# A two-layer graph network on one core: the second half of each pair is turned by DMA instead of TensorE

## The diff under test

In rows 1 to 6 all four exponential tiles of a pair are split into unmasked f16 parts. The direct tiles are these parts times the kept adjacency (f16 0 or 1); the parts are also turned by DMA, two tiles at a time, and the turned tiles are the turned parts times the adjacency of the mirrored group, which is now loaded in the direct layout. TensorE's block transposes of these rows go. The unit vectors and layer 1's input are turned straight from SBUF, not by way of DRAM, and `unitT` has a block-major layout. The first mask group of layer 1 is loaded in row 6 in place of row 4.

```diff
-MGROUP0_STEP = 4
+MGROUP0_STEP = 6
-        unitT_hi = sb("unitT_hi", [P, KD, N], F16)
+        unitT_hi = sb("unitT_hi", [P, NB, KD, P], F16)
...
-                    load_turned(a, b, 3 - m, slot)
+                    load_direct(b, a, m - 2, slot)
...
-            def store_units(g):
+            def turn_units(g):
+                sync.wait_ge(unit_hi_ready, g + 1)
                 sync.wait_ge(unit_ready, g + 1)
-                sync.dma_start(unit_dram[g].rearrange("h (b p) d -> p h b d", p=P), unit_of(g)).then_inc(unit_stored[g], 16)
-
-            def load_unitT(g):
-                sync.wait_ge(unit_stored[g], 16)
                 for half, to in enumerate((unitT_hi, unitT_lo)):
-                    sync.dma_start_transpose(to[:, :, g * GW:(g + 1) * GW], unit_dram[g, half]).then_inc(unitT_loaded[g], 16)
+                    sync.dma_start_transpose(to[:, g * GB:(g + 1) * GB].rearrange("p b k i -> p (b k) i"),
+                                             unit_of(g)[:, half].rearrange("p b d -> p (b d)")).then_inc(unitT_loaded[g], 16)
...
-            def turn_far(a, b):
+            def turn_far(a, b, part):
...
+                    sync.dma_start_transpose(far_turned[:, h, 2 * part:2 * part + 2].rearrange("p r (s i) -> p (r s) i", s=GB),
+                                             far_parts[:, h, 2 * part:2 * part + 2].rearrange("p r i -> p (r i)")).then_inc(far_loaded[part], 16)
...
@@ SyncE: pair_far(a, b) @@
...
-                    sync.wait_ge(prob_ready, t0 + 2 * m + 2)
+                    sync.wait_ge(kept_ready, 4 * k + m + 1)
...
+                    if m == 0:
+                        turn_far(a, b, 0)
                     sync.wait_ge(mask_ready, u0 + m + 1)
...
+                    if m == 1:
+                        turn_far(a, b, 1)
...
@@ ScalarE: pair_far(a, b) @@
...
-                for r in range(2):
-                    exponentials(t0 + r, c0 + r, f0 + r, r, GB)
+                for r in range(GB):
+                    exponentials(t0 + r, c0 + r, f0 + r, r, GB, 0, GB * (k - 1) + r + 1 if n else None)
                     high(r)
-                unit_kept(u0, 0, 2 * k + 1)
-                for r in range(2, GB):
-                    exponentials(t0 + r, c0 + r, f0 + r, r, GB)
-                    heads(t0 + r, r)
-                unit_mask((u0 + 1) % 4, 2, 16 * ((u0 + 1) // 4))
-                heads(t0 + 4, 0)
-                heads(t0 + 5, 1)
-                unit_blocks(u0 + 2, 0)
-                unit_kept(u0 + 3, 2, 2 * k + 2)
+                    if r in (1, 2):
+                        unit_kept(u0 + r - 1, r - 1, 4 * k + r)
+                unit_kept(u0 + 2, 2, 4 * k + 3)
+                unit_kept(u0 + 3, 3, 4 * k + 4)
...
@@ VectorE: pair_far(a, b, between), the new loop @@
+                for r in range(GB):
+                    if r % 2 == 0:
+                        keep_unit(r // 2)
                     damping(a, b * GB + r, c0 + r, f0 + r, r)
+                    low(r)
+                    if n:
+                        block_copied(b - 1, r, t0 - GB + r)
+                    dve.wait_ge(kept_ready, 4 * k + r // 2 + 1)
+                    dve.wait_ge(far_lo_ready, GB * k + r + 1)
+                    masked_parts(t0 + r, r, kept(r // 2)[:, r % 2 * GW:(r % 2 + 1) * GW], far_parts[:, 0, r, :], far_parts[:, 1, r, :], lambda ap: ap)
+                    beside()
+                keep_unit(2)
+                keep_unit(3)
+                beside()
+                dve.wait_ge(kept_ready, 4 * k + 4)
+                for x in range(GB):
+                    dve.wait_ge(far_loaded[x // 2], 32 * (k + 1))
+                    masked_parts(t0 + GB + x, x, kept_block(x), halved(far_turned[:, 0, x]), halved(far_turned[:, 1, x]), halved)
+                    beside()
...
-            def block_scores(r, f):
-
-                pe.wait_ge(exp_ready, f + 1)
-                for x in range(GB):
-                    ins = pe.transpose(score_ps(r)[:, x * P:(x + 1) * P], expo[:, r, x * P:(x + 1) * P], ident[:, :])
-                ins.then_inc(score_done, 1)
```

More of the change, by code:

```diff
@@ L92, in scores_before @@
 def scores_before(a):
-    return GB * a + STEP_TILES * pairs_before(a) - 2 * far_before(a)
+    return GB * a + STEP_TILES * pairs_before(a) - GB * far_before(a)
 def heads_before(a):
-    return GB * a + STEP_TILES * pairs_before(a) - 4 * far_before(a)
+    return GB * a + STEP_TILES * (pairs_before(a) - far_before(a))
 class Steps:
@@ L152, in z_lo_of, with x1_half_of @@
             return big16[:, g, GB * AUG:GB * (AUG + D)].rearrange("p (b d) -> p b d", d=D)
+        def x1_half_of(g, h):
+            return big16[:, g, h * GB * D:(h + 1) * GB * D]
         def x1_hi_of(g):
-            return z_hi_of(g)[:, :, 0:D]
+            return x1_half_of(g, 0).rearrange("p (b d) -> p b d", d=D)
         def x1_lo_of(g):
-            return z_lo_of(g)
-        unitT_hi = sb("unitT_hi", [P, KD, N], F16)
-        unitT_lo = sb("unitT_lo", [P, KD, N], F16)
+            return x1_half_of(g, 1).rearrange("p (b d) -> p b d", d=D)
+        unitT_hi = sb("unitT_hi", [P, NB, KD, P], F16)
+        unitT_lo = sb("unitT_lo", [P, NB, KD, P], F16)
         feat = sb("feat", [P, G, GB * (AUG + D)], F16)
@@ L189, in gnn_program @@
         w_comb_sb = setup_w[:, 2 * KD * D:4 * KD * D].rearrange("p (k n) -> p k n", k=2 * KD)
-        early_x1T = mgroup[:, 1, :].bitcast(F16).rearrange("p (g h k i) -> p g h k i", g=EARLY, h=2, k=KD)
+        far_all = mgroup[:, 1, :].bitcast(F16).rearrange("p (t h r i) -> p t h r i", t=2, h=2, r=GB)
+        far_parts, far_turned = far_all[:, 0], far_all[:, 1]
         norm_bc = sb("norm_bc", [P, 2, GW], F32)
@@ L206, in gnn_program, with kept, kept_block @@
         mixw = rows
[L207 to L216, removed]
+        def kept(m):
+            return prob[:, m, :].bitcast(F16)
+        def kept_block(x):
+            return work[:, 6 * GW:8 * GW].bitcast(F16).rearrange("p (s i) -> p s i", s=GB)[:, :, x * P:(x + 1) * P]
         def halved(ap):
@@ L284, in x1T_of @@
         def x1T_of(g, h):
[L285 to L286 removed]
+            return (unitT_hi, unitT_lo)[h][:, g * GB:(g + 1) * GB]
         sync_passed, act_passed, dve_passed = sem("sync_passed"), sem("act_passed"), sem("dve_passed")
@@ L307, in gnn_program @@
         unitT_ready = sem("unitT_ready")
-        unit_stored = [sem(f"unit_stored{g}") for g in range(G)]
         unitT_loaded = [sem(f"unitT_loaded{g}") for g in range(G)]
@@ L345, in gnn_program @@
         far_lo_ready = sem("far_lo_ready")
-        far_loaded = sem("far_loaded")
+        far_loaded = [sem(f"far_loaded{part}") for part in range(2)]
         kept_ready = sem("kept_ready")
@@ L354, in gnn_program @@
         x1_ready = sem("x1_ready")
-        x1h_stored = sem("x1h_stored")
-        early_x1T_loaded = [sem(f"early_x1T_loaded{g}") for g in range(EARLY)]
         x1T_loaded = [sem(f"x1T_loaded{g}") for g in range(G)]
@@ L454, in _ @@
             load_unit(0, 1, 1, 3)
[L455 to L459, removed]
+            for g in range(1, PROMPT - 1):
+                turn_units(g)
             def load_norms(a):
@@ L491, in pair @@
                         store_turned(a, b, m // 2, slot)
-            def turn_far(a, b):
+            def turn_far(a, b, part):
                 k = far_before(a) + b - a - 1
[L496 to L500, removed]
+                masked = tiles_before(a)[0] if b == a + 1 else tiles_before(a)[0] + GB + (b - a - 1) * STEP_TILES - 2 + 2 * part
+                sync.wait_ge(far_hi_ready, GB * k + 2 * part + 2)
+                sync.wait_ge(far_lo_ready, GB * k + 2 * part + 2)
+                sync.wait_ge(prob_lo_ready, masked)
                 for h in range(2):
-                    sync.dma_start_transpose(far_turned(h).rearrange("p r (s i) -> p (r s) i", s=GB),
-                                             far_parts[:, h].rearrange("p r i -> p (r i)")).then_inc(far_loaded, 16)
+                    sync.dma_start_transpose(far_turned[:, h, 2 * part:2 * part + 2].rearrange("p r (s i) -> p (r s) i", s=GB),
+                                             far_parts[:, h, 2 * part:2 * part + 2].rearrange("p r i -> p (r i)")).then_inc(far_loaded[part], 16)
             def pair_far(a, b):
-                t0 = tiles_before(a)[0] + GB + (b - a - 1) * STEP_TILES
+                k = far_before(a) + b - a - 1
                 u0 = tiles_before(a)[2] + 2 + (b - a - 1) * 4
@@ L520, in pair_far, with turn_x1, masks_stored @@
                     else:
-                        store_turned(a, b, 3 - m, slot)
-                if b < G - 1:
-                    turn_far(a, b + 1)
+                        store_direct(b, a, m - 2, slot)
+                    if m == 1:
+                        turn_far(a, b, 1)
             def load_mgroup(ig, slot):
                 sync.dma_start(mgroup[:, slot, :].bitcast(U8), mask_spill[ig].rearrange("p b i -> p (b i)")).then_inc(mgroup_loaded[slot], 16)
-            def store_x1(a):
+            def turn_x1(a):
```

(179 more changed lines are left out.)

21 lines of the change are left out of this document (3 added, 18 removed).

## The program it belongs to

```python
def layer0(x, adj, W):                       # x 4096x256, adj 4096x4096 int32
    Wh = x @ W.T
    norms = norm(Wh, axis=1, keepdims=True)
    sim = Wh @ Wh.T / (norms * norms.T + 1e-8)
    sim = where((adj > 0) | eye(N), sim, -inf)
    return softmax(sim, axis=1) @ Wh
def layer1(x, adj, ...):
    mask = (adj > 0)
    agg = mask @ x / max(mask.sum(1), 1)
    both = concat([x @ W_self + b_self, agg @ W_nb + b_nb])
    return relu(both @ W_comb + b_comb)
x = layernorm(x + layer0(x, adj, W))
x = layernorm(x + layer1(x, adj, ...))
```

## Baseline

| | before |
|---|---|
| time, median of 3 | 878.36 us (876.25 to 879.7) |
| the profiled execution | 876.79 us, span 875.0 us |
| TensorE busy | 855.9 us, 98% |
| VectorE busy | 585.5 us, 67% |
| ScalarE busy | 374.8 us, 43% |
| DMA | 146.89 MB, 62.1% of 16 engines' span |
| TensorE clock granted | 0.999 of full |

### One profiled run, no edit

How to read it: one execution, slowest core, us unless ns; L and a number is a source line. 1 busy time by engine, 2 the same in 40 slices (tenths; PEclk the granted TensorE clock), 3 DMA queues, 4 the chain that set the end, 5 groups by cost and what they waited for, 6 DMA issues and landing times.

```text
span 875.0 us, 18251 instructions
## 1 busy us (share of the span) xinstructions
PE 855.9 (98%) x6871; PEld 685.3 (78%) x6871; DVE 585.5 (67%) x1336; ACT 374.8 (43%) x619; POOL 66.5 (8%) x177
## 2 busy tenths in 40 slices
PE   8999999999999999999999999989999999999997
PEld 6867777777777777777777777768888888888886
DVE  2777887879767797778878878889525333333333
ACT  4867656656556565555656556554210000000000
POOL 2400000000000000000000000011101110001101
PEclk9999999999999999999999999999999999999999
DMA  7997685567777777798879699865753303321300
GB/s 201 276 218 193 178 220 151 151 169 209 188 175 213 206 206 191 179 229 209 209 201 232 181 221 318 207 173 140 201 89 133 115 19 109 115 87 47 115 19 19
DMA packets 209566, 146.89 MB, mean 168 GB/s; under 512 B 123473, under 2 KB 187234, under 8 KB 208450
## 3 DMA queue, kind: packets, MB, share of 16 engines
q1 hardware_dynamic: 209282, 145.28, 62.1%
q0 software_dynamic: 192, 0.41, 0.2%
HBM read 95.83 MB, written 28.85 MB: 142 GB/s over the span
## 4 chain that ended last, share of the span: by engine, by line
issue 81%; PE 10%; POOL 5%; DVE 2%; ACT 1%; POOLq 1%; DMA 0%; DVEq 0%; SPq 0%; ACTq 0%
PE ps L1355 3%; POOL rstd L656 3%; POOL var_eps L654 2%; PE ps L1446 1%; PE ps L1448 1%; PE ps L1447 1%; PE ps L1386 1%; PE ps L1388 1%; PE ps L1387 1%; ACT mask L724 1%; PE ps L1440 1%; DMA feat<-xT 0%; ACT prob_hi L719 0%; DVE feat L873 0%; DVE work L1025 0%
## 5 line engine op out<-in xcount | busy, mean ns | idle before, releaser
L1446 PE MATMUL ps<-feat,prob_hi 128*128 128x257 f16 x1024 | 280.7, 274 | 4.0 <-DVE prob_lo L1032 3.9
L1448 PE MATMUL ps<-feat,prob_lo 128*128 128x257 f16 x1024 | 279.7, 273 | 0.0
L1447 PE MATMUL ps<-feat,prob_hi 128*128 128x256 f16 x1024 | 278.7, 272 | 0.0
L1635 PE MATMUL ps<-big,mgroup 128*128 128x257 f16 x992 | 219.2, 273 | 0.0
L1636 PE MATMUL ps<-big,mgroup 128*128 128x256 f16 x992 | 219.2, 273 | 0.0
L719 ACT ACTIVATE prob_hi<-work 128x512 f16<-128x512 f32 x172 | 106.6, 628 | 104.4 <-DVE work L992 42.1
L1032 DVE SCALAR_TENSOR_TENSOR prob_lo<-work,prob_hi 128x512 f16<-128x512 f32 x172 | 117.2, 686 | 22.6 <-ACT prob_hi L719 20.9
L1446 PEld LDWEIGHTS ps<-feat,prob_hi 128*128 128x128 f16 x1024 | 99.8, 97 | 30.3 <-DVE prob_lo L1032 5.4
L1447 PEld LDWEIGHTS ps<-feat,prob_hi 128*128 128x128 f16 x1024 | 100.4, 98 | 24.7
L712 ACT ACTIVATE work<-ps 128x512 f32<-128x512 f32 (+2 forms) x144 | 79.2, 552 | 74.2 <-PE ps L1388 70.7
L1448 PEld LDWEIGHTS ps<-feat,prob_lo 128*128 128x128 f16 x1024 | 99.5, 97 | 13.4
(11 more groups left out here) (142 smaller groups left out, 995.6 us busy)
## 6 DMA issues: line engine op xcount, KB each, us to landing
adj_sb<-adjT SPq DMA_DIRECT2D x128, 512.0 KB, 4.5
mask_spill<-mask SPq DMA_DIRECT2D x128, 128.0 KB, 4.0
mgroup<-mask_spill SPq DMA_DIRECT2D x8, 2048.0 KB, 8.0
xres<-x SPq DMA_DIRECT2D x8, 512.0 KB, 5.8
x1h_dram<-big SPq DMA_DIRECT2D x16, 256.0 KB, 5.5
out<-rows SPq DMA_DIRECT2D x32, 128.0 KB, 1.7
feat<-xT SPq DMA_DIRECT2D x7, 512.0 KB, 6.8
unit_dram<-feat SPq DMA_DIRECT2D x7, 512.0 KB, 4.5
```

What stands on the lines that cost most here:

```text
L1446: pe.matmul(acc(D + 1), prob_hi[:, s, cols], feat_hi_of(g)[:, r, 0:D + 1], start=start, stop=False)
L1447: pe.matmul(acc(D), prob_hi[:, s, cols], feat_lo_of(g)[:, r, :], start=False, stop=False)
L1448: return pe.matmul(acc(D + 1), prob_lo[:, s, cols], feat_hi_of(g)[:, r, 0:D + 1], start=False, stop=stop)
L1635: pe.matmul(agg_ps(q, D + 1), lhsT, z_hi_of(g)[:, r, 0:D + 1], start=(jb == 0), stop=False)
```

## Expected

The prediction took TensorE to bound the kernel where the change acts: 878.4 us, less 21.6 us of transposes, plus 3 us lost in rows 5 and 6, less 1 us at the start, gives 859 us, range 853 to 871 us.

## Timing with the edit

The edit saved 1.6% of the run time.

The kernel after takes 864.16 us (median of 4 runs, 862.51 to 866.43) against 878.68 us before: a ratio of 0.9841, interval 0.981 to 0.9871. That is faster by 14.5 us; 859 us was forecast. The profiled execution has a span of 862.3 us against 875.0 us.

What follows compares the result with a forecast made beforehand.

Steps and rivals of the forecast that it cites:

- TensorE bounds the rows: From 440 to 520 us TensorE is busy in 79.84 of 80 us, so time is gained only by taking work off it.
- 168 transposes at 0.13 us are 21.6 us: Eight f32 transposes in each of 21 pairs of rows 1 to 6 leave TensorE, 0.13 us each, 21.6 us gained.
- VectorE does about the same work and still fits: Per pair, VectorE's passes and products go from 11.6 to 12.2 us, fitting a pair that shrinks from 16.8 to 15.8 us.
- ScalarE got lighter: ScalarE's work was forecast to get lighter; no size was given.
- 3 us are lost in rows 5 and 6 alone: Layer norm pieces do not fit in rows 5 and 6, with two pairs and one; 3 us taken back.
- The doubt about DMA: In far pairs, DMA might bind at 17.5 us a pair, kernel about 893 us; slower by over 0.5% had chance 0.09.
- the forecast of 15.8 us: Length of a pair after the change, shrunk from 16.8 us.
- 1 us at the start: At the start, the units save a trip through DRAM, perhaps 1 us gained.
- Layer 1 stays as it is: Layer 1 stays bound by TensorE; the sum has no term for it.

## Afterwards

### Why the prediction was right, and where it missed

The forecast was 859 us, from 853 to 871 us, and the kernel takes 864.16 us: right in its direction and range, 5 us too low in its sum. The main cause of the outcome is what it named: the 168 f32 transposes were work of an engine that was busy for 98% of the span. TensorE's time without its waits fell by 20.4 us, from 862.1 to 841.7 us; of this 7.7 us went into new waits, which leaves the 12.7 us between the spans. The medians lie 14.5 us apart; the difference of 1.8 us is within what single executions of one kernel differ by (before, 876.25 to 879.7 us). That the time fell into the range rests on this main term; the loss was forecast too small and in the wrong rows.

- **TensorE bounds the rows.** Right. In the kernel before, with 126 of the 168 transposes taken out and no work put in their place, TensorE's own time fell by 13.8 us, 12.8 us of it in the rows, and the kernel's by 8.1 us.
- **168 transposes at 0.13 us are 21.6 us.** Right. 20.4 us is what left, 0.12 us each; a stretch at half clock in the kernel after hides an estimated 1.6 us more, which makes it 22.0 us at full clock, 0.13 us each.
- **VectorE does about the same work and still fits.** Right for its work: busy 585.5 us before and 589.6 us after. With the adjacency loads cut to an eighth and VectorE's work kept, TensorE was busy for all of 440 to 520 us, so VectorE is no limit in the long rows. ScalarE got lighter as forecast, 374.8 to 354.6 us.
- **3 us are lost in rows 5 and 6 alone.** This step missed, in size and in place. The forecast took 3 us back because the layer norm's pieces would not fit beside VectorE's work in these short rows, which have two pairs and one. From the start of row 5 to layer 1 TensorE waited 5.0 us, and 5.5 us before, so the waits did not grow there; only the half clock, an estimated 1.6 us, was lost there. The loss stands in rows 1 to 4, from 0 to 8.5 us of waits. Over the whole kernel the waits grew by 7.7 us, with the half clock about 9.3 us in all. VectorE did not lack time, it stood: 38.1 us of waiting for the DMA transposes, 3.54 us of it in the first far pair. The third turned tile of a pair (tile 6) needs the PSUM bank that VectorE frees, VectorE frees it after the products of tiles 6 and 7, and these need the second transposes. SyncE issued those behind a 512 KB adjacency load and a 128 KB mask store. Issued ahead of them, the same work took 855.28 us, TensorE's waits went back to 13.1 us and VectorE's for the transposes to 14.5 us. With the loads cut to an eighth and the order kept, the kernel took 853.01 us. The reordering took back 7.5 of the 7.7 us of waits, so the main cause of the loss is the order of SyncE's queue. The forecast had counted each engine's work against the length of a pair and not followed which transfer ends which wait.
- **The doubt about DMA.** The forecast had it as a limit of throughput, 17.5 us a pair and 893 us, and gave all slower outcomes 0.09. The 17.5 us do not come out of its rows: 14.1 us of DMA and 2.7 us more are 16.8 us, a pair's length before, and the other 0.7 us had no row. The limit did not come: the busy share rose from 0.84 to 0.98 between 440 and 520 us, and three pairs of row 3 took 15.3 us each (first transposes at 388.71 and 434.60 us), against the forecast of 15.8 us. DMA cost time as a delay in a queue, not as a limit; with the share at 1.00 in the same stretch, the kernel with the second transposes issued ahead of the load was 9 us faster than the kernel after.
- **1 us at the start.** Missed. Without the trip through DRAM, the first attention matmul that waits starts at 46.74 us, and before at 46.78 us; it waits 1.03 us for VectorE in both. This start differs by 1.0 us between executions, but alike in both: two variants of the kernel after with the same start had 45.76 and 45.83 us, and one of the kernel before had 45.79 us. The units' transposes were not what ended last there.
- **Layer 1 stays as it is.** Right, 256.1 us in both.

A second, smaller part of the loss: at the ends of rows VectorE put four sums of 1.41 us in all ahead of the one that frees the bank. With them behind it, the late transposes left in place, TensorE's waits fell by 2.8 us (by 4.4 us at the ends of rows) and the kernel took 860.85 us, 3.3 us less, an interval that overlaps that of the kernel after. Whether this adds to the reordering of the transposes was not tried; with the reordering alone 3.1 us of these waits are left, of 12.5 us.

The Trainium skill, "DMA: Bandwidth & Descriptors", section "Two DMAs through the same engine are not ordered", says that descriptors of one queue of one engine start in order. The trace agrees as far as it goes: the transposes landed after a median of 4.1 us with the second ones issued behind a whole load, after 3.4 us with these issued ahead of it, and after 3.2 us behind loads of an eighth. The page's warning there, that the writes may complete out of order, is shown by no run here.

### What to carry to other kernels

When an engine at its limit gets rid of work, sum the work of the others as a first step, then follow the buffer that it needs next: who frees it, behind which instructions in program order, and which transfer those wait for. A transfer that another engine needs within microseconds should be issued ahead of the bulk that has a whole stage's time; here two moved lines took the kernel from 864.16 to 855.28 us, over half of what the whole change was worth. The busy share of DMA near 1 said little here, and the time from issue to landing said more.

### What was not expected of the hardware

- **Half clock after one wait.** In the kernel after, TensorE idled 2.50 us at the end of row 6, and the granted clock then was 0.50, the 1.2 GHz level, until about 582.5 us. TensorE's timeline and the stretches (the clock stands ahead of the last two numbers):

```profile
579.13 0.35 PE L1384 MATMUL ps<-feat,prob_hi 128*128 128x257 f16 x1 [2.50 <-DVE big L1079]
579.27 0.42 PE L1385 MATMUL ps<-feat,prob_hi 128*128 128x256 f16 x1
579.48 0.42 PE L1386 MATMUL ps<-feat,prob_lo 128*128 128x257 f16 x1
...
582.76 0.27 PE L1326 MATMUL ps<-unitT_hi,unitT_lo 128*128 128x256 f16 x1
582.87 0.27 PE L1384 MATMUL ps<-feat,prob_hi 128*128 128x257 f16 x1
```

```profile
580.00:581.00 1.00, 1.00 (x7) 0.68 (x6) 0.38 (x1) 0.25 (x1) 0.00 (x0) 0.50 1.11 211
...
583.00:584.00 1.00, 1.00 (x12) 0.88 (x10) 0.73 (x2) 0.93 (x3) 0.00 (x0) 1.00 1.04 442
```

  Matmuls start 0.21 us apart there in place of 0.11 us; 3.3 us at half rate are about 1.6 us lost, an estimate. The kernels with the reordered transposes and with the narrow loads have the same 2.5 us wait and the same dip, and from the end of this wait to layer 1 all three take 27.0 us (27.04, 27.05 and 26.99 us). The kernel with the four sums moved waits 1.66 us there, has no dip and takes 25.8 us from there; the kernel before, with a wait of 1.43 us, has none either. The length of the wait alone does not settle it: with the four sums moved TensorE waited 2.60 us in the first pair of row 1, and the clock stayed at 1.00:

```profile
205.00:206.00 1.00, 0.00 (x0) 0.00 (x0) 1.00 (x3) 0.61 (x1) 0.00 (x0) 1.00 0.76 268
206.00:207.00 1.00, 0.56 (x6) 0.52 (x7) 1.00 (x4) 0.97 (x3) 0.00 (x0) 1.00 0.47 92
```

  The three kernels with the dip had waited once more 7.6 us earlier, for 1.0 to 1.8 us; ahead of the 2.60 us there is no wait of 0.3 us or more for 38 us. What tips the clock stays open.
- **A run of transposes is not priced linearly.** Taking three of each four away freed 12.8 / 126 = 0.10 us each, and taking all four away 0.12 to 0.13 us each. As far as the two kernels compare, the first of a run costs more than those behind it.
- **DMA transposes from SBUF to SBUF** of 128x1024 f16 land 3.1 to 3.2 us after issue at best, and take SyncE 1.24 to 1.3 us each to issue; behind other transfers the issue of two took up to 4.3 us, and they landed up to 6.3 us after issue.
